# Loading order, order of the first attention and place of three small jobs in an eight-core transformer kernel

**Profiler page.** The page is one execution under the profiler, slowest core; times in us unless marked ns, Lnnn a source line. Parts: engine busy times, 40 slices in busy tenths (PEclk is TensorE's granted clock), DMA queues, the critical chain, the costliest instruction groups (busy, mean ns, idle before and its releaser), DMA issues.

```text
span 262.7 us, 5187 instructions; the slowest of 8 cores (256.6 to 262.7 us)
## 1 busy us (share of the span) xinstructions
PE 239.5 (91%) x1448; PEld 177.7 (68%) x1457; DVE 155.3 (59%) x527; ACT 161.9 (62%) x543; POOL 89.9 (34%) x111
## 2 busy tenths in 40 slices
PE   8699988998997989997999989998999968988996
PEld 3459844895566755795658855795658834857995
DVE  2013539954799448973599447973499443445333
ACT  2136626985598665995589765995589752652120
POOL 3062008900498005930198005930198000000000
PEclk9756999999999999999999999999999999999999
DMA  6999999993006000060004100060000000000000
GB/s 149 220 283 349 348 321 332 339 338 148 9 1 240 2 0 2 0 242 0 2 2 170 72 0 1 1 242 0 0 5 1 2 0 0 1 4 0 2 0 10
DMA packets 5566, 25.23 MB, mean 96 GB/s; under 512 B 780, under 2 KB 2124, under 8 KB 4770
## 3 DMA queue, kind: packets, MB, share of 16 engines
q1 hardware_dynamic: 5170, 24.31, 27.8%
q10 hardware_dynamic: 368, 0.59, 0.8%
HBM read 24.83 MB, written 0.07 MB: 95 GB/s over the span
## 4 chain that ended last, share of the span: by engine, by line
PE 39%; issue 33%; DVE 15%; POOL 4%; ACT 4%; DMA 3%; DVEq 0%; SPq 0%; POOLq 0%; ACTq 0%
PE ps L650 5%; PE ps L460 5%; PE ps L516 4%; DVE rot_cos L955 3%; DMA wkv_a<-in_wkv_a 3%; PE ps L546 3%; PE ps L660 3%; PE ps L622 3%; DVE rot_sin L968 2%; DVE turned L992 2%; PE ps L482 2%; POOL rstd L850 2%; PE ps L471 2%; PE ps L632 1%; PE ps L528 1%
## 5 line engine op out<-in xcount | busy, mean ns | idle before, releaser
L865 POOL TENSOR_TENSOR rnorm<-sumsq,minus_half 128x4 f32<-128x4 f32 x48 | 49.0, 1022 | 34.6 <-DVE sumsq L975 34.4
L765 ACT ACTIVATE probs<-ps,row_min 128x128 f32<-128x128 f32 (+1 forms) x128 | 38.3, 355 | 3.9 <-DVE row_min L1003 3.8
L850 POOL TENSOR_TENSOR rstd<-safe_var,minus_half 128x1 f32<-128x1 f32 x10 | 5.6, 556 | 94.5 <-DVE safe_var L1047 56.1
L460 PE MATMUL ps<-wqkv,x_shift_t 128*128 128x256 f32 x96 | 30.7, 412 | 3.3 <-DVE rot_cos L955 2.1
L1003 DVE TENSOR_REDUCE row_min<-ps 128x2 f32<-128x256 f32 (+1 forms) x64 | 25.1, 393 | 12.0 <-PE ps L516 9.1
L429 PE MATMUL ps<-warm 128*128 128x512 bf16 x95 | 29.2, 415 | 1.6 <-DVE warm L1130 1.2
L516 PE MATMUL ps<-keys_t,queries_t 128*128 128x256 f32 x96 | 29.3, 387 | 0.0
L858 POOL TENSOR_TENSOR rot_cos<-rot_cos,rot_sin 128x256 f32<-128x256 f32 x36 | 26.9, 749 | 6.2 <-DVE rot_sin L968 5.3
L773 ACT ACTIVATE probs_t<-ps 128x256 f32<-128x256 f32 (+1 forms) x64 | 24.5, 383 | 7.1 <-PE ps L528 6.5
L546 PE MATMUL ps<-values,probs_t 128*128 128x65 f32 x192 | 28.6, 272 | 0.0
L723 ACT ACTIVATE squares<-ps 128x256 f32<-128x256 f32 x48 | 18.6, 387 | 15.5 <-PE ps L460 15.1
(11 more groups left out here) (144 smaller groups left out, 451.4 us busy)
## 6 DMA issues: line engine op xcount, KB each, us to landing
wqkv<-in_wqkv SPq DMA_DIRECT2D x6, 1536.0 KB, 25.4
wqkv<-in_experts SPq DMA_DIRECT2D x8, 768.0 KB, 5.7
wo_w<-in_wo_w SPq DMA_DIRECT2D x6, 853.0 KB, 20.3
w_full<-in_w_full SPq DMA_DIRECT2D x6, 128.0 KB, 25.6
row<-in_row SPq DMA_DIRECT2D x1, 578.0 KB, 10.5
wqo_a<-in_wqo_a SPq DMA_DIRECT2D x1, 512.0 KB, 8.1
const<-in_const SPq DMA_DIRECT2D x1, 268.0 KB, 11.3
w_rest<-in_w_rest SPq DMA_DIRECT2D x1, 258.0 KB
```

Source lines behind the costliest of these rows:

```text
L460: pe.matmul(ps[:, QK + g % 2, 0:2 * GD], x_shift_t[:], wqkv[:, l % SLOTS, 2 * GD * g:2 * GD * (g + 1)], start=True, stop=True).then_inc(qk ...
L765: act.activation(probs[:, n % 2, h, 0:keys], found, ACT.Exp, bias=row_min[:, n % 2, h:h + 1], scale=-1.0).then_inc(p_sb, 1)
L865: pool.tensor_tensor(rnorm[:, m % 2], sumsq[:, m % 2], minus_half[:], ALU.pow).then_inc(rn_sb, 1)
```

**Starting point.**

| what | value |
|---|---|
| median of 3 runs | 265.37 us (264.04 to 265.98) |
| the profiled execution's own time | 264.51 us |
| its span, slowest core | 262.7 us |
| spans of the eight cores | 256.6 to 262.7 us |
| TensorE busy | 239.5 us (91%) |
| VectorE busy | 155.3 us (59%) |
| ScalarE busy | 161.9 us (62%) |
| GpSimd busy | 89.9 us (34%) |
| first cross-attention, from its first key projection to the start of its residual sum | 9.79 to 34.71 us |
| TensorE clock granted in 9.80 to 35.10 us, mean | 0.73 of full |
| the three constants on VectorE, at 28.59, 28.73 and 28.93 us | 0.22, 0.29, 0.15 us |
| issue of `ctx_t` and then of the first `wkv_a` part on SyncE's queue | at 1.17 and 1.75 us |
| first `wkv_a` part, from issue to landing | 8.0 us |

**Task.**

```python
x = x + tanh(g_xattn[0]) * cross_attention_0(layernorm(x), ctx)   # 16 heads of 64, 77 keys, ctx 77x64
x = x + tanh(g_ffn[0])   * local_transformer(layernorm(x))        # 6 layers: windowed attention (16 heads of 64) + gated FFN
x = x + tanh(g_xattn[1]) * cross_attention_1(layernorm(x), ctx)   # 16 heads of 8, 77 keys
x = x + tanh(g_ffn[1])   * experts(layernorm(x))                  # 8 experts, top 2, width 512
```

**Change tried.**

- `ctx_t` is loaded by ScalarE's queue, second in its order, and no longer by SyncE's; the first part of `wkv_a` moves up to second place in SyncE's.
- The times of `FIRST_PLAN`, and so the order of block 0 on each engine, are new.
- The warm-up matmuls ahead of the first key projection are 4, not 6.
- The two casts go from VectorE inside block 0 to ScalarE behind block 0 (with a semaphore of their own); the scaled query bias and the halved gate go behind the copy of the next block's tokens on VectorE.
- GpSimd multiplies the masked keys once the last normalisation of block 2 (`un_sb`) is done.

```diff
--- before.py
+++ after.py
@@ -52,7 +52,7 @@
 LAST = BLOCKS - 1
 KEYS = [CTX] + [P] * DEPTH + [CTX]
 
-WARM = {"start": 9, "keys": 6, "drain": 2, "first_norm": 8, "residual": 2, "norm": 3, "gelu": 2, "second_norm": 11,
+WARM = {"start": 9, "keys": 4, "drain": 2, "first_norm": 8, "residual": 2, "norm": 3, "gelu": 2, "second_norm": 11,
         "second_queries": 1, "second": 1, "expert_norm": 7}
 
 
@@ -94,30 +94,29 @@
 
 FIRST_PLAN = {
 
-    "turn_tokens": (4600,),
-    "project_keys": (5600, 6670),
-    "project_values": (8210, 8424),
-    "project": (6456, 7740, 7996, 10601, 10857, 12012, 12268, 14505),
-    "mask": (7525, 9276, 10386, 11797, 13134, 13549, 14825, 16270),
-    "scores": (7526, 9277, 10387, 11798, 13135, 13550, 14826, 16271),
-    "transpose_probs": (10133, 11584, 12921, 13863, 15040, 16057, 17401, 18412),
-    "weigh_values": (11156, 12493, 14077, 15308, 16539, 17770, 19001, 20232),
-    "transpose_heads": (13349, 14719, 15736, 16967, 18626, 19492, 20660, 21464),
-    "output": (15843, 17074, 18198, 18733, 19599, 20767, 21571, 22158),
-    "copy_input": (4973,),
-    "copy_keys": (6733, 8701),
-    "copy_values": (9491, 10237),
-    "copy_qk": (7063, 8316, 8530, 11466, 11638, 12803, 13936, 15840),
-    "exponent": (9031, 11006, 12343, 12975, 14108, 14846, 16826, 17286),
-    "copy_probs": (10728, 12065, 13435, 14568, 15562, 16548, 17882, 18892),
-    "copy_heads": (13764, 15306, 16377, 18160, 19171, 19866, 21034, 21837),
-    "gates": (17000,),
-    "copy_odd_keys": (6733, 7803),
-    "minimum": (8193, 10493, 11928, 12374, 13711, 14126, 16414, 16847),
-    "invert_sums": (11851, 13188, 14772, 16003, 17234, 18465, 19696, 20927),
-    "divide_heads": (12154, 13401, 14985, 16216, 17447, 18678, 19909, 21140),
-    "constants": (17001,),
-    "bias": (18900,),
+    "turn_tokens": (4750,),
+    "project_keys": (5300, 6370),
+    "project_values": (7868, 8124),
+    "project": (6156, 7226, 7440, 9831, 10301, 10750, 13147, 14378),
+    "mask": (7653, 8976, 10514, 11669, 12084, 13360, 14805, 15822),
+    "scores": (7654, 8977, 10515, 11670, 12085, 13361, 14806, 15823),
+    "transpose_probs": (10087, 11456, 12398, 13575, 14592, 16037, 17054, 17964),
+    "weigh_values": (11028, 12612, 13843, 15074, 16305, 17536, 18768, 19999),
+    "transpose_heads": (13040, 14271, 15716, 16947, 18178, 19469, 20427, 21230),
+    "output": (15502, 16733, 17268, 18285, 19255, 20534, 21337, 21925),
+    "copy_input": (5123,),
+    "copy_keys": (6433, 7931),
+    "copy_values": (9212, 9937),
+    "copy_qk": (6763, 7760, 9040, 10428, 11338, 12248, 14375, 15007),
+    "exponent": (8580, 10878, 11510, 12596, 13334, 14547, 15732, 16838),
+    "copy_probs": (10600, 11970, 13056, 14097, 15350, 16559, 17535, 18445),
+    "copy_heads": (13794, 15179, 16192, 17813, 18933, 19842, 20800, 21603),
+    "gates": (18723,),
+    "copy_odd_keys": (6433, 7503),
+    "minimum": (8230, 10193, 11091, 12246, 12661, 13937, 15382, 16399),
+    "invert_sums": (11723, 13307, 14538, 15769, 17000, 18231, 19463, 20694),
+    "divide_heads": (11936, 13520, 14751, 15982, 17213, 18444, 19676, 20907),
+    "bias": (21105,),
 }
 SECOND_PLAN = {
 
@@ -302,7 +301,7 @@
         def landed(eng, name):
             eng.wait_ge(loaded[name], 16 * LOADS[name])
 
-        names = """const_sb warm_sb zero_sb tanh_sb tab_sb ones_sb
+        names = """const_sb c16_sb warm_sb zero_sb tanh_sb tab_sb ones_sb
             ka_ps ka_sb ka_odd_sb va_ps va_sb kc_ps kc_sb vc_ps vc_sb kch_sb bq_sb
             ln_stats ln_mom ln_var ln_rstd ln_out xt_ps xt_sb
             qk_ps v_sb sq_sb ss_sb rn_sb sn_sb co_sb early_ad_sb ad_sb un_sb t_ps t_sb
@@ -310,7 +309,7 @@
             sh_ps sx_sb fx_ps fx_sb fg_ps fa_ps fg_sb fh_sb fy_ps fy_sb lr_sb table_sb
             lg_ps rt_dve rt_act eg_ps eu_ps eg_sb eh_sb ey_ps ey_sb stored""".split()
         s_ = {n: sem(n) for n in names}
-        (const_sb, warm_sb, zero_sb, tanh_sb, tab_sb, ones_sb,
+        (const_sb, c16_sb, warm_sb, zero_sb, tanh_sb, tab_sb, ones_sb,
          ka_ps, ka_sb, ka_odd_sb, va_ps, va_sb, kc_ps, kc_sb, vc_ps, vc_sb, kch_sb, bq_sb,
          ln_stats, ln_mom, ln_var, ln_rstd, ln_out, xt_ps, xt_sb,
          qk_ps, v_sb, sq_sb, ss_sb, rn_sb, sn_sb, co_sb, early_ad_sb, ad_sb, un_sb, t_ps, t_sb,
@@ -369,7 +368,6 @@
                 sp.dma_start(dst, src).then_inc(semaphore, 16)
 
             load(resid[:], t["x"], loaded["x"])
-            load(ctx_t[:], t["ctx_t"], loaded["ctx"])
             load(wkv_a[:, 0:INNER], t["wkv_a"][:, 0:INNER], loaded["ctx"])
             load(wqo_a[:, 0, HALF:INNER], t["wqo_a"][:, HALF:INNER], loaded["wq_b"])
             load(wqo_a[:, 1, :], t["wqo_a"][:, INNER:2 * INNER], loaded["wo_a"])
@@ -672,7 +670,8 @@
             attention(0)
             keep_warm("first_norm")
             transpose_tokens(1, local, ln_out, LN_L + 1)
-            pe.wait_ge(const_sb, 4)
+            pe.wait_ge(const_sb, 2)
+            pe.wait_ge(c16_sb, 2)
             for blk in range(1, LAST):
                 attention(blk)
                 feed_forward(blk - 1)
@@ -828,9 +827,13 @@
                     act.activation(silu[:, e % 2, :], ps[:, e % 2, :], ACT.Silu).then_inc(eg_sb, 1)
 
             load(const[:, 0:P], t["const"][:, 0:P], loaded["ident"])
+            load(ctx_t[:], t["ctx_t"], loaded["ctx"])
             load(wqo_a[:, 0, 0:HALF], t["wqo_a"][:, 0:HALF], loaded["wq_a"])
             load(wkv_a[:, INNER:2 * INNER], t["wkv_a"][:, INNER:2 * INNER], loaded["wv_a"])
             attention(0)
+            landed(act, "const")
+            act.activation(ident16[:], ident, ACT.Copy).then_inc(c16_sb, 1)
+            act.activation(mask16[:], mask_row.unsqueeze(1).to_broadcast([P, GH, P]), ACT.Copy).then_inc(c16_sb, 1)
             for blk in range(1, LAST):
                 copy_tokens(blk)
                 attention(blk)
@@ -892,6 +895,7 @@
 
             def later_head_keys():
                 pool.wait_ge(kc_sb, 1)
+                pool.wait_ge(un_sb, 2 * G)
                 pool.tensor_tensor(head_keys_c[:], keys_c[:].unsqueeze(1).to_broadcast([P, H, CTX]),
                                    head_of.unsqueeze(2).to_broadcast([P, H, CTX]), ALU.mult).then_inc(kch_sb, 1)
 
@@ -927,18 +931,15 @@
                 dve.wait_ge(zero_sb, 1)
                 dve.tensor_copy(*keys_copy(a, 1)).then_inc(ka_odd_sb, 1)
 
-            def constants_16(blk, i):
-                landed(dve, "ident")
-                landed(dve, "const")
-                dve.tensor_copy(ident16[:], ident).then_inc(const_sb, 1)
-                dve.tensor_copy(mask16[:], mask_row.unsqueeze(1).to_broadcast([P, GH, P])).then_inc(const_sb, 1)
-                landed(dve, "small")
-                dve.tensor_scalar(bq_scaled[:], bq_c, -HC ** -0.5, None, ALU.mult).then_inc(bq_sb, 1)
-
             def first_bias(blk, i):
                 landed(dve, "row")
                 dve.wait_ge(tanh_sb, 1)
                 add_bias(0)
+
+            def small_constants():
+                landed(dve, "small")
+                dve.tensor_scalar(bq_scaled[:], bq_c, -HC ** -0.5, None, ALU.mult).then_inc(bq_sb, 1)
+                dve.wait_ge(tanh_sb, 1)
                 dve.tensor_scalar(half_gate[:], tgate[:, 3:4], 0.5, None, ALU.mult).then_inc(const_sb, 1)
 
             def later_values():
@@ -1026,7 +1027,7 @@
                                   rsum[:, n % 2].unsqueeze(2).to_broadcast([P, GH, hd]), ALU.mult).then_inc(o_sb, 1)
 
             def attention(blk):
-                steps = {"copy_odd_keys": copy_odd_keys, "constants": constants_16, "bias": first_bias, "turn_cos": turn_cos, "sum_squares": sum_squares, "turn_sin": turn_sin,
+                steps = {"copy_odd_keys": copy_odd_keys, "bias": first_bias, "turn_cos": turn_cos, "sum_squares": sum_squares, "turn_sin": turn_sin,
                          "turn_sum": turn_sum, "unit_norm": unit_norm,
                          "minimum": minimum, "invert_sums": invert_sums, "divide_heads": divide_heads}
                 for name, g in due(blk, steps):
@@ -1137,9 +1138,10 @@
             dve.wait_ge(y_sb, 1)
             layer_norm(LN_L, resid, local)
             copy_tokens(1)
+            small_constants()
             dve.wait_ge(tab_sb, 6)
             landed(dve, "small_rest")
-            dve.wait_ge(const_sb, 5)
+            dve.wait_ge(const_sb, 3)
             for blk in range(1, LAST):
                 attention(blk)
                 feed_forward(blk - 1)
```

**Forecast.** The prediction took the start to wait for data, then for TensorE, partly at its lower clock. Earlier keys 0.8, casts 0.3 and the later multiply 1.75 sum to 2.85 us off 265.37 us: 262.5 us, range 260.0 to 264.8.

**Outcome.** Faster: a run takes 0.61% less time than it did.

| | before | changed |
|---|---|---|
| median of 18 runs each, same chips | 266.81 us | 263.87 us |
| ratio, 95% interval | | 0.9939 (0.9910 to 0.9969) |
| the profiled execution's own time | 264.51 us | 263.78 us |
| its span, slowest core | 262.7 us | 262.0 us |

The ratio and its interval compare fast executions alone: some executions of any kernel meet a slower state of the chip (up to 281.25 us before), and the medians in the table are over all 18, so they lie further apart than the ratio does. The prediction was a gain of 2.85 us (1.1%), and 262.5 us.

What follows compares the result with a forecast made beforehand.

Steps and rivals of the forecast that it cites:

- this term at 1.75 us: Second windowed block: GpSimd's masked-keys multiply holds back VectorE's last normalisation (2.47 against 0.43 us); waiting for it gains 1.75 us.
- The expectation that work reading PSUM isn't disturbed by the multiply: Second windowed block: once the multiply waits for the last normalisation, only VectorE work that reads PSUM runs beside it.
- the step that valued the earlier keys at 0.8 us: Kernel start: first keys issued one place earlier, past an order occupying its queue for 0.58 us; landing 0.8 us earlier.
- the 0.3 us for the casts: First block: three casts on VectorE delayed a division in the chain by 0.3 us; on ScalarE they fall idle.
- the new orders and the shorter warm-up are worth nothing either way: First attention: new order worth little by itself, TensorE being the limit; warm-up two matmuls (0.86 us) shorter, gap about 2 us.
- its way to a slower kernel: Slowest core: shorter warm-up makes the low clock last some 9 us longer, costing 4.5 us, 267 us; held unlikely.
- the clock of the slowest core still falls: Start, slowest core: the gap ahead of the keys stays about 2 us, its clock still falls, nothing gained there.
- a gap closed and so a clock kept on all cores: Start: gap ahead of the keys closed on all cores would give some 257 us; held unlikely.

**Why the prediction was wrong in size and right in direction.**

**The main cause of the measured gain is the later multiply of the masked keys; nothing else in the change shows a gain.** Held back in the kernel before and nothing else changed, it cut the second windowed block from 31.56 to 29.75 us, a ratio of 0.9964 (0.9932 to 0.9996); the whole change without it measured 1.0002 (0.9967 to 1.0037), against 0.9939 with it. I had put this term at 1.75 us. It measured 1.81 us, because VectorE's last normalisation had taken 2.47 us beside the multiply and takes 0.43 us ahead of it. The expectation that work reading PSUM isn't disturbed by the multiply held: a division took 0.29 us beside it. The Trainium skill, "SBUF — State Buffer", section "Who interferes with whom", says that a VectorE instruction with two SBUF inputs contends with a GpSimd one that reads SBUF, and that one with at most one SBUF input, outside the modes that use two ports, doesn't. The trace agrees on both: the normalisation that started 0.07 us behind the 2.26 us multiply ended 0.28 us behind it, and the division wasn't held.

**Wrong: the step that valued the earlier keys at 0.8 us.** I took the key weights as what the first attention waits for, and didn't ask what TensorE needs next. The keys came even sooner than I had said, 5.72 us instead of 9.79 us on the slowest core of each profile. But the weights of the first queries, which had landed before the keys, then took 9.7 us instead of 5.1 us, and TensorE idled 4.81 us for them: the queries started at 11.64 us where they had started at 11.10 us. With the loading order changed alone, the first cross-attention's output came at 34.15 us in the median of the cores, against 34.05 us before, and the ratio was 1.0002 (0.9973 to 1.0031). With the query weights put right behind the key weights on the same queue, the queries started at 7.67 to 8.92 us and the kernel took 259.27 us against 265.74 us before, a ratio of 0.9755 (0.9676 to 0.9833, from few executions; the later multiply is in it): so their lateness was the price, and the start was worth far more than I had put on it.

**How the query weights came to be late.** Two things add up, in medians of eight cores: 1.25 us of the 3.4 us come with the key weights ahead on SyncE's queue, 2.15 us with the context's 64 short rows ahead in ScalarE's own queue (the time from issue is 4.8 us before, 6.05 us without the context ahead, 8.2 us changed); the context ahead also delays their issue by 0.6 us. The Trainium skill, "DMA: Bandwidth & Descriptors", section "Queues, rings and completion order", says that each DMA engine takes packets from the queues in turn; the times fit that, but no run here shows the packets' turns. It isn't only a matter of who comes first, either: from 2 to 8 us the kernel before moved 1.02 to 1.25 MB on each core, the changed one 0.82 to 0.88 MB on one core of each neighbouring pair (0 and 1, 2 and 3 and so on) and 1.27 to 1.30 MB on its partner, and the query weights were the later ones on the first of the two in every pair. Why the pairs share so unevenly isn't shown.

**Right in block 0, and not counted behind it: the 0.3 us for the casts.** The wait was there: before, TensorE idled 0.26 to 0.33 us behind the delayed division on seven of eight cores (1.00 us on the eighth), and in the changed kernel none of that idle time is left; whether the casts' move or the new orders removed it wasn't tried apart. But the same casts and small constants in their new place (the scaled bias among them, which went behind a copy on VectorE and not to ScalarE) come with a next block that is 0.23 us longer: it is 24.48 to 24.49 us with only the loads changed, and 24.64 to 24.72 us with the loads put back and the rest as changed. Of these, 0.15 us are seen at the first projection of block 1, which starts 0.25 us behind its operand's copy where it was 0.10 us, right when VectorE's two moved constants end. TensorE's first projection of block 1, before (first fence) and changed (second fence):

```profile
37.62 1.10 PE L460 MATMUL ps<-wqkv,x_shift_t 128*128 128x256 f32 x4 [0.43 <-issue]
```

```profile
38.19 1.10 PE L458 MATMUL ps<-wqkv,x_shift_t 128*128 128x256 f32 x4 [0.59 <-DVE half_gate L943]
```

The code's own wait for constants there (`const_sb` at 2) is met by two memsets long before, so why the projection starts with the halved gate's end is open. Block 2 is 0.12 us shorter even without the multiply's wait (31.45 us). So behind block 0 the moved jobs cost about 0.1 us net, if they are what lengthens and shortens these blocks. Which of them does it was not tried.

**Not borne out: that the new orders and the shorter warm-up are worth nothing either way.** From the first query projection to the output of block 0 it is 24.16 us in the median of the cores before, 24.50 us changed, and 25.17 us with the context's load put back to its old place, although the idle time of the casts is gone. That kernel was at the low clock for about 14 us in the median, instead of about 10 us before. The forecast had a longer low clock from the shorter warm-up as its way to a slower kernel; its direction shows in these profiles. No run separates the warm-up from the orders, and the times don't settle the size: 0.9960 (0.9922 to 0.9997) with the loads put back, against 0.9939 (0.9910 to 0.9969).

**Right for another reason: the clock of the slowest core still falls.** I had kept it out of the sum, since I expected the idle stretch of about 2 us ahead of the keys to stay. On the slowest core it went, and another of 4.81 us ahead of the queries took its place, which I hadn't foreseen; the core ran at 0.50 (1.2 GHz) from 12 to 24 us in both kernels. That this term came out at nothing is luck. What I called unlikely, a gap closed and so a clock kept on all cores, I had priced at 257 us. The query weights behind the key weights came near it: gaps of up to 2.03 us were left ahead of the queries, but six of eight cores stayed at 1.00 through the first attention, and that kernel took 259.27 us.

**The sum.** Predicted: 0.8 + 0.3 + 1.75 = 2.85 us. Shown by the stretches: no gain for the start (its medians differ by 0.5 us the other way, within a spread of 6 us between cores), -0.23 + 0.12 + 1.81 for the blocks, so 1.7 us; measured 1.6 us.

**What to carry to other kernels.**

When the DMA engines are busy throughout, a load moved ahead can hold another one back: list every operand that the next few instructions need, and price a new order by the landing of the last of them, not of the first. A small load with short rows is not free ahead of a large one in its queue (2.15 us here), and not quick behind one (19 KB took up to 8.8 us there). And an operation off the critical path, such as a GpSimd multiply whose result was first read 139 us later, can cost most of its length on the path (1.81 of 2.26 us) when it starts beside a VectorE operation that reads SBUF twice: look for one record of a group that is several times its siblings.

**What the runs showed of the hardware.**

- The length of the idle stretch alone doesn't say whether TensorE's clock falls. In the kernel before, one core idled 1.01 us ahead of its keys and was granted 0.57 from 10 to 12 us, then 0.50; with the query weights on the keys' queue, a core idled 1.28 us ahead of its queries and stayed at 1.00 for its whole span, and so did one with only the multiply held back, which idled 1.41 us ahead of its keys.
- Cores 0 and 1, 2 and 3, 4 and 5, 6 and 7 went in pairs at the start. In the changed kernel, without the multiply's wait, and with only the loading order changed, exactly one core of each pair moved 0.75 to 0.89 MB from 2 to 8 us and its partner 1.21 to 1.35 MB, and in all twelve pairs the first had its query weights later. Before, it was 1.02 to 1.25 MB on every core. What sets which core is served first isn't shown.
- The second cross-attention has a low stretch of its own on some cores: from the end of the last windowed block to the second residual sum it took 17.7 us on most and 18.3 us on three of eight in the changed kernel (granted 0.59 from 232 to 236 us on the slowest).
- In four of the experiments (the change without the multiply's wait, the loading order alone, the loading order taken back, and the context behind the keys) some cores took longer for the experts at the end, up to 29.6 us instead of 27.4 us, so their times carry this too. On the slowest core of the change without the multiply's wait the granted clock there was neither 1.00 nor 0.50 over long stretches:

```profile
252.00:256.00 4.00, 4.00 (x32) 4.00 (x31) 1.52 (x4) 0.60 (x1) 0.00 (x0) 0.81 0.00 0
256.00:260.00 4.00, 4.00 (x32) 4.00 (x31) 1.21 (x3) 0.60 (x1) 0.00 (x0) 0.81 0.00 0
```

```profile
252.00:256.00 4.00, 4.00 (x33) 4.00 (x32) 1.74 (x3) 0.60 (x1) 0.00 (x0) 0.81 0.00 0
```

```profile
252.00:256.00 4.00, 4.00 (x38) 4.00 (x38) 1.40 (x4) 0.88 (x2) 0.00 (x0) 1.00 0.00 0
```
